# A fused decoder layer on eight cores: rope columns loaded behind the first weight quad, exchanged copies moved to ScalarE, norm 2 moved into the last stage

**Trace summary.** How to read it: one execution, slowest core, us unless ns; L and a number is a source line. 1 busy time by engine, 2 the same in 40 slices (tenths; PEclk the granted TensorE clock), 3 DMA queues, 4 the chain that set the end, 5 groups by cost and what they waited for, 6 DMA issues and landing times.

```text
span 258.4 us, 7743 instructions; the slowest of 8 cores (254.1 to 258.4 us)
## 1 busy us (share of the span) xinstructions
PE 233.2 (90%) x3285; PEld 194.2 (75%) x3285; DVE 165.0 (64%) x334; ACT 141.6 (55%) x272; POOL 96.7 (37%) x116
## 2 busy tenths in 40 slices
PE   7797875989999995779999999999999999999983
PEld 2696764956887783668988989988988898885551
DVE  2224788845785544345558759855892996555885
ACT  2245552675644641346668575586655645779180
POOL 1103195894576350484142168725255130000001
PEclk9955696799999999999999999999999999999998
DMA  5999005940000202850213204042200000000001
GB/s 107 280 248 258 8 4 126 366 120 0 0 3 0 60 21 81 245 154 4 79 18 147 82 3 162 4 163 84 81 3 3 4 4 3 3 5 3 0 3 36
DMA packets 12277, 19.19 MB, mean 74 GB/s; under 512 B 1239, under 2 KB 10068, under 8 KB 12244
## 3 DMA queue, kind: packets, MB, share of 16 engines
q1 hardware_dynamic: 12244, 18.71, 24.9%
HBM read 18.48 MB, written 0.23 MB: 72 GB/s over the span
## 4 chain that ended last, share of the span: by engine, by line
PE 47%; DVE 6%; ACT 3%; issue 2%; POOL 2%; DVEq 0%; ACTq 0%; POOLq 0%
PE banks L1334 12%; PE banks L156 11%; PE banks L169 10%; PE banks L1351 8%; ACT xa_PB L1501 2%; PE banks L1403 1%; PE banks L1367 1%; POOL all_CW L134 1%; DVE xa_PB L1619 1%; PE banks L1374 1%; DVE xa_D L1716 1%; DVE xa_RD L1633 1%; DVE xa_D L1719 1%; ACT L1575 0%; DVE xa_RAW L1709 0%
## 5 line engine op out<-in xcount | busy, mean ns | idle before, releaser
L1501 ACT ACTIVATE xa_PB<-banks,xa_BIA,xa_SCL 125x896 f32<-125x896 f32 x48 | 50.1, 1095 | 33.1 <-PE banks L1334 32.6
L134 POOL TENSOR_TENSOR all_CW<-all_CTX,all_CH 128x500 fp32r<-128x500 f32 x24 | 31.9, 1329 | 57.7 <-ACT all_CH L129 57.4
L1619 DVE TENSOR_SCALAR xa_PB<-xa_PB 125x1792 f32<-125x1792 f32 x24 | 27.8, 1157 | 34.7 <-ACT xa_PB L1501 34.7
L169 PE MATMUL banks<-all_WVhigh,all_CH 128*125 128x256 f32 x96 | 28.1, 293 | 0.0
L169 PE MATMUL banks<-all_WVlow,all_CH 128*125 128x256 f32 x96 | 26.9, 281 | 0.0
L169 PE MATMUL banks<-all_WVhigh,all_CW 128*125 128x256 f32 x96 | 26.9, 280 | 0.0
L156 PE MATMUL banks<-all_CH,all_WKhigh 128*128 128x500 f32 x48 | 21.2, 441 | 3.8 <-POOL xa_V L1265 3.4
L169 PEld LDWEIGHTS banks<-all_WVhigh,all_CH 128*125 128x125 f32 x96 | 17.8, 186 | 2.3 <-issue 1.3
L156 PE MATMUL banks<-all_CW,all_WKhigh 128*128 128x500 f32 x48 | 18.7, 389 | 0.0
L156 PE MATMUL banks<-all_CH,all_WKlow 128*128 128x500 f32 x48 | 18.6, 387 | 0.0
L169 PEld LDWEIGHTS banks<-all_WVlow,all_CH 128*125 128x125 f32 x96 | 17.8, 185 | 0.9
(11 more groups left out here) (234 smaller groups left out, 644.7 us busy)
## 6 DMA issues: line engine op xcount, KB each, us to landing
all_CTX<-in_ctxT SPq DMA_DIRECT2D x12, 500.0 KB, 3.8
xa_RAW<-in_w_gating SPq DMA_DIRECT2D x4, 512.0 KB, 5.6
la_QUT<-in_W_quT SPq DMA_DIRECT2D x4, 384.0 KB, 10.3
la_QUT<-in_W_o SPq DMA_DIRECT2D x3, 512.0 KB, 8.2
xa_RAW<-in_w_linear SPq DMA_DIRECT2D x2, 512.0 KB, 4.6
la_KUA<-in_ku SPq DMA_DIRECT2D x1, 520.0 KB, 8.0
la_WVO<-in_W_qr SPq DMA_DIRECT2D x2, 256.0 KB, 9.9
la_WVO<-in_W_qr SPq DMA_DIRECT2D x4, 128.0 KB, 10.6
```

What stands on the lines that cost most here:

```text
L134: nc.gpsimd.tensor_tensor(self.CW[:, j % 2, kt, :], self.CTX[:, j % 2, kt, :], self.CH[:, j % 2, kt, :], ALU.subtract).then_inc(self.low, 1)
L169: mm = nc.tensor.matmul(v_bank[0:TK, i * H:(i + 1) * H], parts[a][:, j % 2, kt, tokens], self.WV[c][:, kt, :], start=(kt == 0 and a == c), ...
L1501: nc.scalar.activation(PB[:, n % PB_RING, i, :, :], banks[0:TK, 2 * i:2 * i + KT, 0:QW], ACT.Exp, scale=SCL[:, at:at + 1], bias=BIA[:, at: ...
L1619: nc.vector.tensor_scalar(e, e, E_HI, E_LO, ALU.min, ALU.max).then_inc(clipped, 1)
```

**Timings so far.**

| | us |
|---|---|
| median of 3 runs | 261.31 (258.75 to 279.23) |
| the profiled execution | 260.47 |
| its span, slowest core (3) | 258.4 (254.1 to 258.4) |
| PE busy | 233.2 (90%) |
| DVE, ACT, POOL busy | 165.0, 141.6, 96.7 |
| first block | about 0 to 103.2 |
| PE busy, window 16 to 36, granted clock | 17.10 of 20.00, 0.63 |
| PE busy, window 36 to 44, granted clock | 3.43 of 8.00, 0.82 |
| PE busy, window 70 to 84, granted clock | 14.00 of 14.00, 1.00 |
| PE busy, window 92 to 104, granted clock | 8.16 of 12.00, 1.00 |
| first wait of the scores L1334, for POOL's low spread queries L1259 | 1.3 |

**Task.**

```python
x = x + latent_attention(layernorm(x))             # causal, rope on 64 of 192 columns per head
x = x + cross_attention(layernorm(x), ctx, mask)   # ctx (32, 1500, 256), then a norm of the delta
x = x + gated_ffn(layernorm(x))                    # values rounded to fp8 ahead of each product

# latent attention: low-rank queries (192) and keys/values (64)
kv_c = x @ W_kvd + b_kvd;  q_c = x @ W_qd + b_qd
q = concat(q_c @ W_qu + b_qu, rope(q_c @ W_qr + b_qr))   # per head 128 + 64
k = concat(kv_c @ W_ku + b_ku, rope(kv_c @ W_kr + b_kr))
out = softmax(causal(q @ k.T / sqrt(192))) @ (kv_c @ W_vu + b_vu) @ W_o + b_o
```

**Patch.**

- The load of rope half 0 goes out behind query quad 0 instead of behind all four quads. Only `fold(0)` and `fold(1)` stand ahead of the loop; `fold(2)` and `fold(3)` follow the exchanged query tile of step 0, and their rounding and subtraction follow in step 0 too.
- `turn_low`, the exchanged low copies, goes from VectorE to ScalarE: half 0 at the end of ScalarE's step 0, half 1 at the end of its step 2, ahead of the rounding of the cross-attention weights and of the copy of the mask.
- The second half's subtraction on VectorE goes from the end of step 1 to the end of step 2, GpSimd's `turn_high(1)` too. The first two context pieces are split in steps 5 and 6 instead of 3.
- The value product of the fourth context unit goes from step 11 to steps 12 and 13.
- Norm 2's residual, statistics and scales move into the second block, where TensorE's first key product no longer waits for GpSimd's ones; VectorE spreads the low part of the first queries, and GpSimd spreads the high part ahead of its context pieces instead of behind them.

```diff
     DELAY = 3
-    LAST_HEADS = NH - 5
+    LAST_HEADS, LAST_UNIT = NH - 5, HEAD_STEPS + 3
...
-            return {3: (0, 1), HEAD_STEPS: (2,), HEAD_STEPS + 1: (3,), HEAD_STEPS + 2: (4,), HEAD_STEPS + 3: (5,)}.get(k, ())
+            return {5: (0,), 6: (1,), HEAD_STEPS: (2,), HEAD_STEPS + 1: (3,), HEAD_STEPS + 2: (4,), HEAD_STEPS + 3: (5,)}.get(k, ())
...
                 sp.dma_start(KUA[:, :, :], d["ku"]).then_inc(ku_in, 16)
-                for j in range(QUADS):
+                query_quad(0)
+                rope_half(0)
+                for j in range(1, QUADS):
                     query_quad(j)
-                rope_half(0)
                 rope_half(1)
...
                 bias_products()
-                for j in range(QUADS):
-                    fold(j)
+                fold(0)
+                fold(1)
                 constant_products()
...
                         tile(k, 2)
+                    if k == 0:
+                        fold(2)
+                        fold(3)
                     if k == 1:
...
                         values(u - 2)
-                    if unit_after(k) is not None:
+                    if unit_after(k) is not None and k < LAST_UNIT:
                         context.value_product(nc, pe, unit_after(k), bank[1], 0)
+                    if k in (LAST_UNIT + 1, LAST_UNIT + 2):
+                        context.value_product(nc, pe, unit_after(LAST_UNIT), bank[1], k - LAST_UNIT - 1)
                     if known(u - 3):
                         output(u - 3)
-                    if unit_after(k) is not None:
+                    if unit_after(k) is not None and k < LAST_UNIT:
                         context.value_product(nc, pe, unit_after(k), bank[1], 1)
...
+
+                def turn_low(half):
+
+                    for i in range(2):
+                        act.wait_ge(rope_low, 4 * half + 2 * i + 2)
+                        pairs = half_columns(AqS[1][i], half).rearrange("p (k b a r) -> p k b a r", b=2, a=2, r=HR)
+                        for b in range(2):
+                            for at in range(2):
+                                nc.scalar.activation(pairs[:, :, b, at, :], rope_columns(1, i, half, b)[:, :, (1 - at) * HR:(2 - at) * HR], ACT.Copy)
+                    act.wait_ge(kr_low, half + 1)
+                    for at in range(2):
+                        mm = nc.scalar.activation(exchanged(WKS[1], half, at), exchanged(WKR[1], half, 1 - at), ACT.Copy)
+                    mm.then_inc(turned_low, 1)
...
                 copy_latents(C[1][P - KVC:P, :], 2, slice(P - KVC, P))
-                for j in range(1, QUADS):
-                    keep_folded(j)
                 rope_part(0)
+                keep_folded(1)
                 act.wait_ge(small_read, 1)
...
                     if k == 0:
+                        turn_low(0)
+                        keep_folded(2)
+                        keep_folded(3)
+                    if k == 1:
                         rope_part(1)
+                    if k == 2:
+                        turn_low(1)
                     if k == 2:
...
-                act.wait_ge(n2_var, 1)
-                nc.scalar.activation(queries.log[:, :], queries.var[:, :], ACT.Ln).then_inc(n2_log, 1)
-                act.wait_ge(n2_log, 1)
-                nc.scalar.activation(queries.rstd[:, :], queries.log[:, :], ACT.Exp, scale=-0.5).then_inc(n2_rstd, 1)
-
...
-                def turn_low(half):
-
-                    for i in range(2):
-                        dve.wait_ge(rope_low, 4 * half + 2 * i + 2)
-                        pairs = half_columns(AqS[1][i], half).rearrange("p (k b a r) -> p k b a r", b=2, a=2, r=HR)
-                        for b in range(2):
-                            for at in range(2):
-                                nc.vector.tensor_copy(pairs[:, :, b, at, :], rope_columns(1, i, half, b)[:, :, (1 - at) * HR:(2 - at) * HR])
-                    dve.wait_ge(kr_low, half + 1)
-                    for at in range(2):
-                        mm = nc.vector.tensor_copy(exchanged(WKS[1], half, at), exchanged(WKR[1], half, 1 - at))
-                    mm.then_inc(turned_low, 1)
-
...
-
-                def residual(pair):
-                    dve.wait_ge(o_done, UNITS)
-                    dve.wait_ge(x_biased, 1)
-                    nc.vector.tensor_tensor(X[:, pair, :], bank[O_BANK][0:T, pair * H:(pair + 1) * H], X[:, pair, :], ALU.add).then_inc(x_added, 1)
-
-                def norm_statistics():
-                    for pair in range(PAIRS):
-                        dve.wait_ge(x_added, pair + 1)
-                        nc.vector.bn_stats(NS[:, pair, :], X[:, pair, :]).then_inc(n2_stats, 1)
-                    for pair in range(PAIRS):
-                        dve.wait_ge(n2_stats, pair + 1)
-                        nc.vector.bn_aggr(queries.MV[:, pair, :], NS[:, pair, :]).then_inc(n2_aggregated, 1)
-                    dve.wait_ge(n2_aggregated, PAIRS)
-                    nc.vector.tensor_scalar(queries.var[:, :], queries.MV[:, :, 1], EPS, None, ALU.add).then_inc(n2_var, 1)
...
                 mm.then_inc(small_read, 1)
-                for j in range(QUADS):
-                    latents_low(j)
+                latents_low(0)
+                rope_part(0)
+                latents_low(1)
                 dve.wait_ge(small_done, 2)
                 nc.vector.tensor_copy(CC[:, :], bank[M_BANK][0:T, 0:NH]).then_inc(small_read, 1)
-                rope_part(0)
-                turn_low(0)
-                for k, u, project in steps(4):
+                for k, u, project in steps(3):
                     if k == 6:
...
                         sines(k, 4, KR[k % 2][:, :], BKS)
-                    if k == 1:
+                    if k == 0:
+                        latents_low(2)
+                        latents_low(3)
+                    if k == 2:
                         rope_part(1)
-                        turn_low(1)
-                    if u - 3 == UNITS - 1:
-                        for pair in range(PAIRS):
-                            residual(pair)
-                        norm_statistics()
                     if unit_after(k) is not None:
...
                         context.keep_low(nc, dve, unit_after(k), bank[0])
-                        context.keep_values(nc, dve, unit_after(k), bank[1])
+                        if k < LAST_UNIT:
+                            context.keep_values(nc, dve, unit_after(k), bank[1])
+                    if k == LAST_UNIT + 2:
+                        context.keep_values(nc, dve, unit_after(LAST_UNIT), bank[1])
...
                             keys_sines(k)
-                    if k == 1:
+                    if k == 2:
                         turn_high(1)
-                    if k == 2:
+                    if k == 3:
                         for i, (parts, whole) in enumerate(((context.WK, WK0), (context.WV, WV0))):
...
+
+        def spread(engine, b, part):
+
+            shape = [P, KT, HPH, S]
+            return engine.tensor_tensor(QS[part][b % 2][:, :, :, :], QN[part][:, :, (b % 2) * S:(b % 2 + 1) * S].unsqueeze(2).to_broadcast(shape),
+                                        D4[:, :].unsqueeze(1).unsqueeze(3).to_broadcast(shape), ALU.mult)
...
                         pool.wait_ge(s_done, 2 * STEPS * (b - 1))
-                    shape = [P, KT, HPH, S]
                     for part in range(2):
                         pool.wait_ge((q_high, q_low)[part], b // 2 + 1)
-                        nc.gpsimd.tensor_tensor(QS[part][b % 2][:, :, :, :], QN[part][:, :, (b % 2) * S:(b % 2 + 1) * S].unsqueeze(2).to_broadcast(shape),
-                                                D4[:, :].unsqueeze(1).unsqueeze(3).to_broadcast(shape), ALU.mult).then_inc(qs_ready, 1)
-                    pool.wait_ge(qs_ready, 2 * b + 2)
+                        spread(nc.gpsimd, b, part).then_inc(qs_ready, 1)
+                    pool.wait_ge(qs_ready, 2 * b + 1)
...
                 nc.gpsimd.tensor_scalar(BIA[:, :], AT[:, :], CLIP, -CLIP, ALU.mult, ALU.add).then_inc(mask_step, 1)
+                pool.wait_ge(q_high, 1)
+                spread(nc.gpsimd, 0, 0).then_inc(qs_ready, 1)
                 for q in range(SPLIT_LEAD - KT, SPLIT_LEAD):
                     context.split_low(nc, pool, q)
-                spread_queries(0)
                 spread_queries(1)
...
                     j = n // 2
+                    if n == 0:
+                        pe.wait_ge(qs_low_ready, 1)
                     if u == 0:
-                        pe.wait_ge(qs_ready, 2 * b + 2)
+                        pe.wait_ge(qs_ready, 2 * b + 1)
                     if n % 2 == 0:
...
                     b, u = divmod(n, STEPS)
+                    if n == 0:
+                        pe.wait_ge(ones_ready, 2 * V_RING)
                     pe.wait_ge(context.v_ready, n + 1)
...
-                pe.wait_ge(ones_ready, 2 * V_RING)
                 context.products(nc, pe, EARLY_UNITS - 2, bank[K_BANK], bank[V_BANK])
```

(34 more changed lines are left out.)

**Effect.** The changed kernel takes 262.89 us (median of 12 runs, 261.67 to 277.72); the kernel before took 261.51 us beside it (median of 12). The profiled execution took 262.4 us, its slowest core (again core 3) spans 260.4 us.

A forecast was written before the change was run, and what follows sets the result against it. TensorE was taken to set the time. Losses of 3.8 us at the start and 2 in step 2, less 4 gained around the barrier, gave a loss of about 2 us: 263.0 us, range 257.5 to 268.0.

The forecast's parts named there:

- TensorE is the limit from 56 us on: Whole kernel: TensorE is busy throughout from about 56 us, so savings or costs before and around the barrier should reach the end.
- the start's loss: Before the barrier: 3.8 us lost at the first tiles plus about 2 us in step 2.
- The barrier and the spread queries: At the barrier, about 3.1 of 3.4 us go; spreading first queries on two engines saves 0.5 to 1; together about 4.
- Quad 1 behind the rope columns: At the start, 768 KB of rope columns delay quad 1 to about 17.4 us; TensorE idles 2.5 us after quad 0.
- The exchanged tile of step 0: At the start, this tile waits for ScalarE's copies behind a query tile and a key copy: about 4 us idle.
- Step 2: Before the first scores: subtraction, exchanged copies, weight copies and mask make the wait 6 to 7.5 us against 4.4, losing about 2.
- The moved value product: Around the barrier: moving the fourth context unit's value product to later steps fills little; no separate size given.
- The sum: Whole kernel: 3.8 + 2 - 4, a loss of about 2 us, giving 263.0 us.

**Why the prediction was nearly right in the sum, and where its steps missed.**

The change made the kernel slower by 1.05% (a ratio of 1.0105, some 2.7 us of 261.5), and 263.0 us was forecast. The main cause is that the new start makes TensorE wait longer, and that this costs more than the late part saves. From 5 us to its first scores TensorE on the slowest core was idle for 17.5 us instead of 9.4, with about as much busy time (27.8 and 28.7 us). With the late part of the change alone (the barrier's side: norm 2, the value product, the spread queries) the kernel took 254.07 us, 5.0 us less than before by the ratio of 0.9807. The new start costs 7.8 us on top of that. Two waits behind ScalarE's exchanged copies make up most of it: with the late folds put ahead of the exchanged tile, and with the mask and the loads of W_o put ahead of the second half's copies, the changed kernel took 253.64 us, 9.0 us less (known to about 2.4 us). That can be more than 7.8, because the second of these edits also brings the wait just ahead of the first scores below that of the kernel before, to 2.3 us from 4.4.

Point by point:

- **TensorE is the limit from 56 us on, so the start's loss reaches the end.** Right. On the slowest core the last output product of the first block came 6.4 us later, and the later gain of 4.4 us came off that: the first cross scores came 2.0 us later, the span grew by 2.0 us.
- **The barrier and the spread queries give about 4 us.** Right in kind; 5.0 us by the ratio, whose interval of 3.9 to 6.2 just takes in the forecast. The wait at the barrier fell from 3.4 to 0.5 us, and that of the first cross scores for the spread queries, 1.3 us, went. On the slowest core that is all: from the last output product to the first cross scores 13.2 us passed before and 8.8 after. What the forecast left out is the clock. On six of the eight cores TensorE also ran partly at the lower clock behind the gap at the barrier (granted 0.57 to 0.72 in the 4 us behind it, 1.00 on the two others): there 14.6 to 14.8 us passed; after the change it was 8.7 to 8.8 on all. The windows of core 0 before (the columns are: us, busy of PE, PEld, DVE, ACT, POOL, granted clock, DMA share, GB/s) show the idle stretch at 95 us and the clock behind it:

```profile
95.00:98.00 3.00, 0.00 (x0) 0.00 (x0) 2.18 (x8) 0.41 (x2) 0.51 (x6) 1.00 0.01 3
98.00:102.00 4.00, 3.68 (x13) 3.16 (x14) 0.73 (x2) 0.00 (x0) 1.37 (x8) 0.57 0.79 264
102.00:106.00 4.00, 3.36 (x22) 2.81 (x22) 1.70 (x4) 2.21 (x5) 1.36 (x2) 1.00 0.85 248
```

  A granted clock of 0.57 is mostly the lower of the two levels, 1.2 GHz. The Trainium skill's page "TensorE: Matmul & The Clock Gate", section "What's actually happening", says that the engine's clock is gated to half unless the engine has been busy; this trace agrees, with 0.57 in the window behind the idle stretch and 1.00 in the next. Another does not fit that so simply: on core 0 of the changed kernel the granted clock was 0.50 from 27 to 35 us, with TensorE busy for 8.00 of the 8.00 us, and there the measurement decides.
- **Quad 1 behind the rope columns costs 2.5 us.** This step missed. The wait is there, 0.7 to 4.1 us by core, and on the slowest core it was too small: TensorE was done with quad 0 at 13.9 us instead of 14.9, and quad 1 came at 18.05 instead of 17.4, so that 4.1 us passed. But it is not a loss of its own: with quad 1 loaded ahead of the rope columns the time was the same (261.88 us, 1.0114), and the first tile waited 1.7 to 4.3 us for the rope columns instead. Whichever goes first, the first tiles need both.
- **The exchanged tile of step 0 waits about 4 us for ScalarE.** Right: 3.9 us on every core. With the two late folds put into that wait the kernel took 258.37 us, 3.8 us less. It is the same TensorE work in another order. The copies' inputs were ready long before: on the slowest core VectorE ended the subtraction of this half at 18.68 us, and ScalarE, idle for some 3.3 us of the next 4.2, started the copies at 25.34, as they stand at the end of its step 0. Putting them earlier there was not tried.
- **Step 2 loses 2 us, because the first scores wait 6 to 7.5 us for the mask behind the second half's copies.** The wait was right (6.8 to 6.9 us; on the slowest core 6.9 against 4.4 before, a loss of 2.5), the account of it incomplete. Ahead of the mask ScalarE spent 2.6 us on the copies, and before them it stood idle for 2.1 us until VectorE had subtracted the second half. Moving the mask ahead of the copies shortened the wait to 2.3 us and gained nothing (263.08 us), because the loads of W_o, which stand behind that same half in SyncE's order, then came too late by 1.7 to 4.2 us on six of eight cores. With these loads moved ahead as well the kernel took 257.58 us, 5.3 us less than the changed kernel. So delaying the second half by a step had a second price, hidden behind the first; the forecast did not follow SyncE's waits. In the changed kernel itself that price was not paid: TensorE waited for W_o on one core only, for 0.9 us.
- **The moved value product fills little.** The traces bear this out: the last wait for the transposed probabilities is 0.6 us before and after. It was not run by itself.
- **The sum.** The loss of the start was forecast at 5.8 us and came to 7.8, the gain at 4 and came to 5.0. The two errors went opposite ways, so that a loss of 2 us was forecast and 2.7 measured; that the sum came so near is in part luck. On the slowest core's traces the term that was too small is the wait for quad 1 (4.1 us for 2.5); the exchanged tile (3.9 for 4) and step 2 (2.5 for 2) were near.

What stays open: how much of the start's loss on the faster cores is the clock. On core 0 the first block ended 10.7 us later, not 6.4. Before, the folds there followed other TensorE work without a gap and ran at the full clock; after, quads 2 and 3 followed the wait of 3.9 us at half of it. From core 0, before and after:

```profile
16.23 1.11 PE L557 MATMUL banks<-la_KUA,la_QUT 128*128 128x65 f32 x8
17.26 0.69 PE L560 MATMUL banks<-la_KUA,la_QUT 128*64 128x65 f32 x16
```

```profile
29.89 1.97 PE L556 MATMUL banks<-la_KUA,la_QUT 128*128 128x65 f32 x8
31.79 1.14 PE L559 MATMUL banks<-la_KUA,la_QUT 128*64 128x65 f32 x16
```

One fold takes 1.7 us in the first and 3.0 us in the second. Core 3, the slowest, ran them at half clock in the profiled execution before as well, so this hardly shows in its 6.4 us. From 5 us to the first scores TensorE was busy 28.7 us on core 3 before and 23.4 to 25.2 us on the seven others; after, it was 27.8 to 29.7 us on all eight, for the same products, at mean granted clocks of 0.80 to 0.92 on the seven before and 0.68 to 0.74 on all eight after. So seven cores spent 2.9 to 6.3 us more on the same products at a lower clock, which the slowest had spent before already. How much of that reached the end of the block was not tried by itself.

**What to carry to other kernels.**

When work moves from one engine to another, look at what stands behind it in the new engine's program, not only at its own cost: here ten copies, 2.3 us together, stood for each half ahead of something that TensorE waited for, once ahead of a tile and once ahead of a mask, and putting independent work and the loads that it needs ahead of these waits gave 9 us back. When a stage is made later, follow every queue that waits for it, that of the DMA issues too: an experiment that takes away the first wait may show no gain only because the next one stands right behind it. And read the gaps of all cores, as the slowest core of one trace may be the one that has the least to lose.

**What the runs showed of the hardware.**

The granted clock made cores with the same program differ by 5 us before any change: 37.7 us to the first scores on core 0, 43.0 on core 3. From 5 us on, TensorE was busy 23.5 us there and 28.7 us here for the same products, at a mean granted clock of 0.88 and 0.75. On core 3 the first fold came after a wait of 0.95 us for its quad, and from the middle of that fold on all folds ran at half clock (1.97 us for eight of their products, 1.11 on core 0).

ScalarE's copies kept their pace where VectorE's did not. On core 3 of the changed kernel four copies of 128 columns took 0.91 us on ScalarE both at 25.34 us, with GpSimd idle, and at 45.85 us, with VectorE and GpSimd at work on the second half. In the kernel before, four such copies on VectorE took 0.63 us at 26.84 us, with GpSimd idle, and 1.08 us at 39.53 us, with GpSimd at work. The subtraction of 512 columns on VectorE took 0.68 us at 18.00 us, with GpSimd idle, and 0.88 us at 46.81 us, with GpSimd at work; in the kernel before it was 1.14 us at 38.46 us, with GpSimd at work too. The Trainium skill's page "SBUF — State Buffer", section "SBUF: two separate sides", says that VectorE (with two inputs there) and GpSimd share one pair of ports and that ScalarE waits for nobody; the rows of the subtraction and of ScalarE's copies agree with it.
